# One branch each on TensorE and VectorE that holds node update, gated layer and end

**Profile.** The page is one execution under the profiler, slowest core; times in us unless marked ns, Lnnn a source line. Parts: engine busy times, 40 slices in busy tenths (PEclk is TensorE's granted clock), DMA queues, the critical chain, the costliest instruction groups (busy, mean ns, idle before and its releaser), DMA issues.

```text
span 838.4 us, 19982 instructions
## 1 busy us (share of the span) xinstructions
PE 796.8 (95%) x6958; PEld 730.1 (87%) x6958; DVE 635.9 (76%) x958; ACT 466.1 (56%) x731; POOL 500.9 (60%) x417
## 2 busy tenths in 40 slices
PE   6899999999999999999999998979999999999981
PEld 5799889988998899989988997779999999899981
DVE  5388777677667776776677664449999999999984
ACT  4377665666566656665666543235555555555531
POOL 3577766676667666766677620167666677667600
PEclk9899999999999999999999999999999999999995
DMA  4874433443344334433443220177776767676610
GB/s 155 259 226 145 134 106 105 138 131 107 106 138 136 108 102 136 133 109 104 137 138 108 75 68 20 62 206 209 217 208 195 220 199 205 197 213 202 205 39 32
DMA packets 63702, 120.11 MB, mean 143 GB/s; under 512 B 9979, under 2 KB 31589, under 8 KB 63670
## 3 DMA queue, kind: packets, MB, share of 16 engines
q0 software_dynamic: 20864, 63.89, 26.7%
q1 hardware_dynamic: 42374, 55.82, 21.2%
q10 hardware_dynamic: 432, 0.00, 0.0%
HBM read 106.50 MB, written 13.18 MB: 143 GB/s over the span
## 4 chain that ended last, share of the span: by engine, by line
PE 84%; DMA 5%; DVE 4%; issue 3%; POOL 2%; SPq 0%; ACT 0%; DVEq 0%; ACTq 0%; POOLq 0%
PE bank L586 27%; PE bank L570 14%; PE u_banks L570 12%; PE bank L736 11%; PE bank L554 5%; PE bank L704 4%; PE u_banks L723 2%; PE bank L706 2%; PE bank L708 2%; DMA xg<-ptab,src_all 2%; POOL xg L338 2%; PE u_banks L724 2%; DMA be2b<-in_be 1%; PE bank L605 1%; DMA xtab<-yn 1%
## 5 line engine op out<-in xcount | busy, mean ns | idle before, releaser
L338 POOL DMA_INDIRECT xg<-ptab,src_all x162 | 174.3, 1076 | 87.1 <-issue 41.7
L338 POOL DMA_INDIRECT xg<-xtab,src_all x162 | 178.6, 1103 | 56.9 <-issue 39.5
L586 PE MATMUL bank<-we_h,hl 128*128 128x256 f32 x648 | 181.2, 280 | 0.0
L586 PE MATMUL bank<-we_h,hh 128*128 128x256 f32 x648 | 180.8, 279 | 0.0
L586 PE MATMUL bank<-we_l,hh 128*128 128x256 f32 x648 | 180.7, 279 | 0.0
L347 POOL TENSOR_TENSOR xl<-raw,xh 128x1024 fp32r<-128x1024 f32 (+1 forms) x40 | 94.6, 2366 | 108.2 <-ACT xh L402 108.2
L874 DVE TENSOR_TENSOR hl<-hf,hh 128x512 fp32r<-128x512 f32 (+1 forms) x164 | 116.0, 710 | 56.7 <-ACT hf L434 56.4
L440 ACT ACTIVATE mf_gate<-mf_gate 128x512 f32<-128x512 f32 x81 | 51.2, 632 | 129.7 <-DVE mf_gate L883 129.4
L586 PEld LDWEIGHTS bank<-we_l,hh 128*128 128x128 f32 x648 | 121.8, 188 | 1.5
L586 PEld LDWEIGHTS bank<-we_h,hh 128*128 128x128 f32 x648 | 121.2, 187 | 1.5
L586 PEld LDWEIGHTS bank<-we_h,hl 128*128 128x128 f32 x648 | 121.6, 188 | 0.0
(11 more groups left out here) (133 smaller groups left out, 2066.8 us busy)
## 6 DMA issues: line engine op xcount, KB each, us to landing
raw<-in_efT SPq DMA_DIRECT2D x40, 512.0 KB, 3.9
eparts<-ex SPq DMA_DIRECT2D x80, 128.0 KB
xh<-eparts SPq DMA_DIRECT2D x40, 256.0 KB
er<-in_eaT SPq DMA_DIRECT2D x80, 64.0 KB
xg<-xtab,src_all POOLq DMA_INDIRECT x162
xg<-ptab,src_all POOLq DMA_INDIRECT x162, 3.8
ptab<-mf_gate SPq DMA_DIRECT2D x5, 250.0 KB
wn<-in_Wn SPq DMA_DIRECT2D x2, 512.0 KB
```

The costliest lines, as they stand in the source:

```text
L338: nc.gpsimd.indirect_dma_start(xg[:, q, t, 0:width], None, table, bass.IndirectOffsetOnAxis(ap=src_all[:, b * TPB + t:b * TPB + t + 1].bit ...
L586: mm = nc.tensor.matmul(bank[4 + c][:, (t % 2) * D:(t % 2 + 1) * D], v[:, q, k, t * P:(t + 1) * P], we2[w][:, k, :], start=(n == 0), stop= ...
```

**Timings so far.**

| what | value |
|---|---|
| median of 3 runs | 840.21 us (838.13 to 840.84) |
| the profiled execution's own time | 840.25 us |
| its span, first to last instruction | 838.4 us |
| mean granted TensorE clock | 0.984 |
| busy: TensorE / VectorE / ScalarE / GpSimd | 796.8 / 635.9 / 466.1 / 500.9 us |
| chain that ended last | PE 84%, DMA 5%, DVE 4%, issue 3% |
| granted clock, 505 to 512 us / 812 to 820 us / 820 to 838.4 us | 1.00 / 0.86 / 0.59 |

**Task.**

```python
# layer 0
e   = relu(edge_attr_256 @ We1 + be1) @ We2 + be2
msg = relu(x[src] + e)
h   = segment_sum(msg, dst)
x   = layernorm(x + relu(((1 + eps) * x + h) @ Wn1 + bn1) @ Wn2 + bn2)
# layer 1, gated
ei   = concat([x[src], edge_attr_64])
core = relu(ei @ W1 + b1) @ W2 + b2
msg  = sigmoid(ei @ Wg + bg) * core
out  = layernorm(segment_sum(msg, dst) + x) * gamma + beta
x    = layernorm(x + out)
```

**Patch.** On TensorE and on VectorE, all code behind layer 0 becomes a function `behind_layer0(gen)`, which is emitted in both arms of the one branch that is left; the branch at layer 1 goes. The four keep-warm matmuls ahead of the last transposes are left out. The instructions of the node update, of layer 1 and of the end are otherwise the same, in the same order. The other engines are not touched.

```diff
# TensorE
+            def behind_layer0(gen):
+                keep_warm(WARM_NODE, bank[0])
+                pe.wait_ge(s_nodew, 16 * 10)
...
+                keep_warm(WARM_EDGE)
+                layer1(gen)
+                pe.wait_ge(L[1]["all_summed"], 1)
+                for t in range(NT):
+                    for k in range(KD):
+                        mm = nc.tensor.transpose(bank[t][0:NP, k * P:(k + 1) * P], acc[:, k, t * NP:(t + 1) * NP], ident[:, :])
+                    mm.then_inc(fin_mm, 1)
             with pe.If(outside < 1):
                 layer0(False)
+                behind_layer0(False)
             with pe.Else():
                 layer0(True)
-            keep_warm(WARM_NODE, bank[0])
-            pe.wait_ge(s_nodew, 16 * 10)
...
-            keep_warm(WARM_EDGE)
-            with pe.If(outside < 1):
-                layer1(False)
-            with pe.Else():
-                layer1(True)
-            keep_warm(WARM_SUMS, bank[0])
-            pe.wait_ge(L[1]["all_summed"], 1)
...
+                behind_layer0(True)
# VectorE
             with dve.If(outside < 1):
                 layer0(False)
+                behind_layer0(False)
             with dve.Else():
                 layer0(True)
-            dve.wait_ge(s_nodew, 16 * 10)
...
-            with dve.If(outside < 1):
-                layer1(False)
-            with dve.Else():
-                layer1(True)
-            nc.vector.memset(clamp[:, :], 0.0).then_inc(L[1]["all_summed"], 1)
...
+                behind_layer0(True)
```

More of the change, by code:

```diff
@@ L625, in _, with n2, x1_t, node_products @@
             outside = pe.value_load(off_i[0:1, 0:1], min_val=0, max_val=1)
+            def behind_layer0(gen):
+                keep_warm(WARM_NODE, bank[0])
+                pe.wait_ge(s_nodew, 16 * 10)
+                for c in range(2):
+                    cols = slice(node_starts[c], node_starts[c] + NHALF[c])
+                    pe.wait_ge(h0_ready, c + 1)
+                    for m in range(KH):
+                        if c == 1:
+                            pe.wait_ge(r1_done, m + 1)
+                        for k in range(KD):
+                            mm = nc.tensor.matmul(bank[m][:, 0:NHALF[c]], wn1[:, k, m * P:(m + 1) * P], hT[:, k, cols],
+                                                  start=(k == 0), stop=(k == KD - 1))
+                        mm.then_inc(n1_mm, 1)
+                def n2(t):
+                    pe.wait_ge(r1_done, KH if (t + 1) * NP <= NHALF[0] else 2 * KH)
+                    if t >= 2:
+                        pe.wait_ge(y_done, t - 1)
+                    for k in range(KH):
+                        mm = nc.tensor.matmul(bank[4 + t % 2][0:NP, 0:D], r1T[:, k, t * NP:(t + 1) * NP], wn2[:, k, :],
+                                              start=(k == 0), stop=(k == KH - 1))
+                    mm.then_inc(n2_mm, 1)
+                def x1_t(t):
+                    pe.wait_ge(x1_done, t + 1)
+                    if t >= 2:
+                        pe.wait_ge(xt_done, t - 1)
+                    for k in range(KD):
+                        mm = nc.tensor.transpose(bank[t % 2][:, k * P:k * P + NP], x1[:, t, k * P:(k + 1) * P], ident[0:NP, 0:NP])
+                    mm.then_inc(xt_mm, 1)
+                def node_products(t):
+                    pe.wait_ge(xt_done, t + 1)
+                    if t >= 2:
+                        pe.wait_ge(p_done, t - 1)
+                    for k in range(KD):
+                        mm = nc.tensor.matmul(bank[2 + t % 2][0:NP, :], acc[:, k, t * NP:(t + 1) * NP], wx[:, k, :],
+                                              start=(k == 0), stop=(k == KD - 1))
+                    mm.then_inc(p_mm, 1)
+                n2(0)
+                n2(1)
+                n2(2)
+                x1_t(0)
+                n2(3)
+                x1_t(1)
+                node_products(0)
+                n2(4)
+                x1_t(2)
+                node_products(1)
+                x1_t(3)
+                node_products(2)
+                x1_t(4)
+                node_products(3)
+                node_products(4)
+                def th_mm(b, half, q):
+                    pe.wait_ge(gathered[1][q], all_gathered(b, half))
+                    e = tiles_of(b) * P
+                    for k in range(KD):
+                        if at_least(b, 1):
+                            pe.wait_ge(L[1]["rl_done"], KD * (b - 1) + k + 1)
+                        for t in range(tiles_of(b)):
+                            nc.tensor.matmul(bank[k][:, t * P:(t + 1) * P], xg[:, q, t, k * P:(k + 1) * P], ident[:, :],
+                                             is_transpose=True, start=(t == 0), stop=False, skip_group_check=True)
+                        nc.tensor.matmul(bank[k][:, 0:e], wp_hi[:, k * P:(k + 1) * P], xh[:, q, 0, 0:e],
+                                         start=False, stop=False, skip_group_check=True)
+                        mm = nc.tensor.matmul(bank[k][:, 0:e], wp[:, k * P:(k + 1) * P], xh[:, q, 0, 0:e],
+                                              start=False, stop=True, skip_group_check=True)
+                        mm.then_inc(L[1]["h_mm"], 1)
+                def u_mm(b, half, q):
+                    pe.wait_ge(loaded[1][q], 16 * (half + 1))
+                    if not at_least(b, 1):
+                        pe.wait_ge(p_done, NT)
+                    else:
+                        pe.wait_ge(L[1]["gate_in"], b)
+                    for c in range(pairs_of(b)):
+                        for t in (2 * c, 2 * c + 1):
+                            where = bank[2 + c][:, (t % 2) * D:(t % 2 + 1) * D]
+                            cols = slice(t * P, (t + 1) * P)
+                            nc.tensor.matmul(where, xh[:, q, 0, cols], wp_hi[:, D:2 * D], start=True, stop=False)
+                            mm = nc.tensor.matmul(where, xh[:, q, 0, cols], wp[:, D:2 * D], start=False, stop=True)
+                        mm.then_inc(L[1]["u_mm"], 1)
+                def c_tile(b, q, t):
+                    c = t // 2
+                    if t == 0:
+                        pe.wait_ge(L[1]["rl_done"], KD * (b + 1))
+                    if t % 2 == 0:
+                        pe.wait_ge(L[1]["seeded"], 2 * b + c + 1)
+                    passes = [(v[:, q, k, t * P:(t + 1) * P], w2[w][:, k, :]) for k in range(KD) for v, w in ((hh, 0), (hh, 1), (hl, 0))]
+                    for n, (lhs, rhs) in enumerate(passes):
+                        mm = nc.tensor.matmul(bank[4 + c][:, (t % 2) * D:(t % 2 + 1) * D], lhs, rhs, start=False, stop=(n == len(passes) - 1),
+                                              skip_group_check=True)
+                    if t % 2:
+                        mm.then_inc(L[1]["z_mm"], 1)
+                def layer1(gen):
+                    def step(b, half, q):
+                        if inside(b):
+                            u_mm(b, half, q)
+                            th_mm(b, half, q)
+                        if inside(b - 1):
+                            for t in range(tiles_of(b - 1)):
+                                c_tile(b - 1, 1 - q, t)
+                        if not inside(b - 1) and at_least(b, 1):
+                            keep_warm(WARM_DRAIN, bank[0])
+                        if inside(b - 2):
+                            scatter(1, b - 2, q, gen)
+                    run_steps(pe, step, NBLK + 1)
+                pe.wait_ge(hi_w, 5)
+                pe.wait_ge(lo_w, 5)
+                for c in range(2):
+                    mm = nc.tensor.matmul(bank[4 + c][:, :], ones_r[:, :], wp[:, :], start=True, stop=True)
+                mm.then_inc(opened, 1)
+                keep_warm(WARM_EDGE)
+                layer1(gen)
+                pe.wait_ge(L[1]["all_summed"], 1)
+                for t in range(NT):
+                    for k in range(KD):
+                        mm = nc.tensor.transpose(bank[t][0:NP, k * P:(k + 1) * P], acc[:, k, t * NP:(t + 1) * NP], ident[:, :])
+                    mm.then_inc(fin_mm, 1)
@@ L936, in _, with behind_layer0, link, layernorm1 @@
             outside = dve.value_load(off_i[0:1, 0:1], min_val=0, max_val=1)
+            def behind_layer0(gen):
+                dve.wait_ge(s_nodew, 16 * 10)
+                dve.wait_ge(dve_const, 1)
+                for c in range(2):
+                    cols = slice(node_starts[c], node_starts[c] + NHALF[c])
+                    nc.vector.scalar_tensor_tensor(out=hT[:, :, cols], in0=hT[:, :, cols], scalar=epsp1[:, 0:1], in1=acc[:, :, cols],
+                                                   op0=ALU.mult, op1=ALU.add).then_inc(h0_ready, 1)
+                for t in range(NT):
+                    nc.vector.tensor_tensor(xn[:, t, :], xn[:, t, :], bn2b[:, :], ALU.add).then_inc(xbn2_done, 1)
+                dve.wait_ge(hi_w, 5)
+                nc.vector.tensor_tensor(w2[1][:, :, :], w2_raw[:, :, :], w2[0][:, :, :].bitcast(F32), ALU.subtract).then_inc(lo_w, 1)
```

(242 more changed lines are left out.)

**After the run.** Faster: a run takes 0.56% less time than it did.

The changed kernel takes 835.14 us (median of 13 runs, 834.0 to 837.9), the kernel before 840.18 us in the same sessions (13 runs); the ratio is 0.9944, with a 95% interval of 0.9932 to 0.9956. That is 5.0 us less. The profiled execution took 836.46 us, with a span of 834.7 us.

What follows compares the result with a forecast made beforehand. The prediction took two hand-overs, where TensorE and VectorE stop for issue without waiting for data, to bound the kernel where the change acts. It summed 3.1 + 4.0 + 0.2 = 7.3 of 840.2, so 833.0 us, range 830.8 to 836.8.

Steps and rivals of the forecast that it cites:

- The stops are the jump: TensorE and VectorE, after the first layer and at the end: four issue stops, 2.60 to 3.27 us, are jumps over the other arm.
- The rival, code that is fetched for the first time: At both places: the stops come from first-time code fetch and remain; 842 us with a new end jump; slower given 0.04.
- The node update starts 3.1 us earlier: After the first layer: without the jump, keep-warm matmuls end near 508.1 and the node update starts 3.1 us earlier.
- That shift is kept, since everything up to the first gathers hangs on it: From node update to the gated layer's first gathers: all hangs on the node update, so the 3.1 us is kept.
- The end gains 4.0 us: At the end: the last transposes start near 816.2 instead of 820.25, 4.0 us earlier.
- 0.2 more from the clock: At the end: TensorE's clock has no 2.6 us stop to fall in, worth perhaps 0.2 us.
- The jump at the end of the arms hides under the stores: At the program's end: the jump falls behind VectorE's last work and should hide under the stores.

**Why the prediction was right in its direction and 2 us too low.**

The forecast was 833.0 us (830.8 to 836.8); 835.14 us were measured, 5.0 us less than before. The main cause is the one forecast: the long jump over the arm that does not run, at two places, on TensorE and VectorE, which stopped these engines for 2.6 to 3.3 us each time. With that arm cut to one instruction (which leaves the general case out), and both branches left where they were, the kernel before had no stop at either place and took 833.44 us where it took 840.86, a ratio of 0.9907 (0.9884 to 0.9930). The number fell inside the range because the range was wide enough for two losses that the sum put at nothing.

*The stops are the jump.* Right. The rival, code that is fetched for the first time, falls with the same run: the code behind the branches was as new as before, and did not stop the engines.

*The node update starts 3.1 us earlier.* Right: 3.29 us in the trace, 2.10 us from the last scatter to the first matmul instead of 5.39.

*That shift is kept, since everything up to the first gathers hangs on it.* This is the first step that failed, in part. It is kept up to the gathers (the first one is issued 4.34 us earlier, 0.85 of it from layer 0). What the step leaves out is the stage behind them. TensorE waits there for gathers, GpSimd can issue a gather only when TensorE has finished with a buffer, and after a wait TensorE ran a block at the lower of its two clock levels (1.2 instead of 2.4 GHz), 3.46 us instead of 1.85. In the profiled execution of the changed kernel TensorE's waits for gathers up to 600 us grew from 4.3 to 6.9 us, and GpSimd's for TensorE over the gated layer from 2.0 to 6.2 us; layer 0's end to the gated layer's last scatter took 309.7 us as against 309.8, so nothing of the 3.29 us was left. With ten extra keep-warm matmuls in each of the first two waits both blocks ran at full clock, those waits were 1.3 and 1.1 us, and the stretch took 306.3 us; that kernel took 834.12 us, 0.9911 of the old time (0.9890 to 0.9932) where the changed kernel has 0.9944 (0.9932 to 0.9956).

How much the median execution loses here is open. In a second trace of the changed kernel the slow block fell where it had been before the change, and the stretch still took 309.2 us. On the other side, with one branch up to the gated layer and the end as before, the kernel gained 4.0 us in the median (836.83 us), all that was to be had at the node update, though its own traced execution, the slowest of its six, lost all of it; and the kernel before with short arms gained 7.4 us in the median, where its trace has 7.0 us taken out at the two places. In the six traced executions that reach the gated layer early, GpSimd's wait for TensorE and the length of the stretch go together, though not strictly: 1.1 us and 306.3, 3.5 and 308.3, 4.0 and 309.2, 5.6 and 310.7, 6.2 and 309.7, 7.0 and 312.8.

*The end gains 4.0 us, and 0.2 more from the clock.* The 4.0 is right: 4.10 us, from 4.67 to 0.57. The 0.2 did not come: the granted clock was 1.00 from 815.2 to 816.2 us, where the four keep-warm matmuls had run at 0.50 before, but the chain through the first two transposes took 0.50 us, 0.44 before.

*The jump at the end of the arms hides under the stores.* This is the second step that failed. Behind VectorE's last work its instructions are fetched while the five output stores run, and SyncE's wait for them grew from 4.9 to 6.3 us. With the arm that does not run cut to one instruction the changed kernel waited 4.9 us again and had no instruction packet beside the stores. Its median was 834.11 us as against 836.04 for the changed kernel beside it, but the intervals of the two overlap; it is the trace that shows the cause. With the end alone moved into the arms the wait was 6.3 us as well, and 3.1 us were gained (837.72 us) instead of 4.1.

The sum as measured in the traces: 3.3 and 4.1 us taken out, 1.4 given back at the stores, which leaves 6.0. The remaining 1.0 us to the measured 5.0 is a subtraction; the waits around the gathers are the likely place, but no run shows it.

**What to carry to other kernels.**

Idle time put down to "issue" on the first instruction behind a branch can be the price of the distance jumped: look whether instruction packets run in that stretch, then either let the code go on inside the arm or make the arm that is skipped short. Short arms were worth at least as much here (833.44 us) and put no long jump beside the stores; but that run left the general case out, and how to keep it with a short jump was not tried. A jump moved to the end of an engine's program is not free where stores still run. And an earlier start ahead of a stage that is fed by gathers can be lost again there: see what the engine does in its waits, and who waits for it.

**What the runs showed of the hardware.**

With two instruction packets of 8 KB (the profile's queue 14) among 0.64 MB of stores SyncE waited 1.1 to 1.4 us longer for the stores, far more than their 0.02 MB would suggest from bytes alone; why it is so much stays open. The store packets went on longer, rather than starting later: the first one came 0.16 us before ScalarE's last instruction ended in the changed kernel and 0.17 us before it in the kernel before.

TensorE's granted clock fell to the lower level behind some waits of 2.4 to 2.8 us for gathers, but not behind each: in the profiled execution of the changed kernel block 0 ran at full clock behind a wait of 2.82 us, block 1 at half behind 2.80 us. The table of stretches (window, us, busy time of TensorE, its weight loads, VectorE, ScalarE and GpSimd with the number of instructions, granted clock, DMA share, GB/s) has 0.86 for the changed kernel from 545 to 557 us, and 1.00 for the one with ten extra keep-warm matmuls in each of the first two waits:

```profile
545.00:557.00 12.00, 6.75 (x35) 5.84 (x36) 4.52 (x5) 2.85 (x5) 7.44 (x8) 0.86 0.75 227
```

```profile
545.00:557.00 12.00, 11.15 (x89) 10.34 (x88) 5.78 (x7) 4.28 (x6) 8.46 (x10) 1.00 0.76 221
```
